# Leaving out eight dummy matmuls per round in a four-layer graph network

### Which function is being tuned?

```
h = relu(layernorm(x)); x = x + softmax(mask(((h @ W) @ h.T) * adj)) @ h          # attention
h = relu(layernorm(x)); x = x + heads(tanh((xt @ C @ xt.T) * adj) @ xt), xt = h @ W + b   # 8 heads of 16
h = relu(layernorm(x)); x = x + gru5(h), each layer: agg = (adj != 0).T @ (h @ weight[l]); h = gru_cell(agg, h)
h = relu(layernorm(x)); x = x + adj @ (h @ weight) + bias                          # convolution
```

### Which lines change?

The two functions and their eight calls are left out; all other work keeps its order, its banks and its waits.

```diff
-            def keep_warm(S, i):
-                pe.wait_ge(S.s_hat, 2 * i + 1)
-                after(pe, S.s_x3, GROUP * i)
-                pe.matmul(S.P[0][:, :, :], W0[:, :], S.HAT[:, :, :], start=True, stop=True)
-
-            def keep_warm_late(S, i):
-                pe.wait_ge(S.s_sc, 2 * QUADS * (i + 1))
-                pe.matmul(S.P[3][:, :, :], W0[:, :], S.HAT[:, :, :], start=True, stop=True)
...
                 at(turn_heads, second, n - 1, 0)
-                at(keep_warm_late, first, n - 1)
                 at(turn_heads, second, n - 1, 1)
-                at(keep_warm_late, second, n - 1)
-                at(keep_warm_late, first, n - 1)
                 at(turn_h2, first, n - 1)
-                at(keep_warm_late, second, n - 1)
                 at(gates_hidden, first, n - 1, 0)
...
                 at(gates_input, second, n - 1, 4)
-                at(keep_warm, first, n)
                 at(similarities, second, n)
-                at(keep_warm, first, n)
                 at(turn_e, first, n)
...
                 at(turn_e, second, n)
-                at(keep_warm, second, n)
-                at(keep_warm, second, n)
                 at(turn_ha, first, n, 1)
```

### What does the profiler show before the change?

One profiled execution on the slowest core, in us unless ns is written; L12 is line 12 of the kernel. 1 busy time (PEld: TensorE's weight loads), 2 busy tenths in 40 slices (PEclk: granted clock), 3 DMA queues, 4 the chain that ended last, 5 costly groups with the idle time before them and its releaser, 6 DMA issues. The chain is left out here.

```text
span 1800.2 us, 31454 instructions
## 1 busy us (share of the span) xinstructions
PE 1633.8 (91%) x10634; PEld 1223.1 (68%) x10634; DVE 1448.3 (80%) x3408; ACT 1222.9 (68%) x2368; POOL 689.2 (38%) x873
## 2 busy tenths in 40 slices
PE   4898998989989898998989989899998989989896
PEld 2576776857667586776867768576675867768575
DVE  3698787887878888787887878878787887878875
ACT  2758667586776767668676675867768686675853
POOL 1243442425434243342524424253343534425243
PEclk8999999999999999999999999999999999999998
DMA  2001000010100101000010100101001010000000
GB/s 83 19 1 42 7 30 19 1 41 6 36 10 6 35 6 41 6 17 29 0 41 6 31 16 0 41 6 41 6 11 30 6 41 6 23 24 1 13 1 12
DMA packets 57646, 35.54 MB, mean 20 GB/s; under 512 B 2944, under 2 KB 53376, under 8 KB 57600
## 3 DMA queue, kind: packets, MB, share of 16 engines
q1 hardware_dynamic: 55728, 33.76, 6.3%
q10 hardware_dynamic: 1872, 1.19, 0.2%
HBM read 26.48 MB, written 8.45 MB: 19 GB/s over the span
## 5 line engine op out<-in xcount | busy, mean ns | idle before, releaser
L917 POOL TENSOR_TENSOR HTL<-HT,HTH 128x512 fp32r<-128x512 f32 x160 | 206.2, 1289 | 394.2 <-DVE HTH L1135 306.0
L923 POOL TENSOR_TENSOR XN<-XT,HT 128x512 f32<-128x512 f32 x160 | 222.3, 1389 | 120.8 <-ACT XT L766 120.8
L902 POOL TENSOR_TENSOR VE<-MV,EPSILON 128x4 f32<-128x4 f32 x128 | 35.0, 273 | 566.3 <-DVE MV L1012 566.3
L763 ACT ACTIVATE XT<-P,BRZ 128x512 f32<-128x512 f32 x160 | 110.4, 690 | 171.6 <-PE P L543 171.4
L503 PE MATMUL P<-HTH,WHHH 128*128 128x512 f32 x480 | 215.1, 448 | 0.0
L504 PE MATMUL P<-HTH,WHHL 128*128 128x512 f32 x480 | 189.3, 394 | 0.0
L1108 DVE SCALAR_TENSOR_TENSOR T<-P,BHH,XT 128x512 f32<-128x512 f32 x160 | 119.0, 744 | 79.1 <-ACT XT L763 79.1
L748 ACT ACTIVATE SC<-SC 128x512 f32<-128x512 f32 x256 | 146.7, 632 | 48.8 <-DVE SC L1062 48.1
L522 PEld LDWEIGHTS P<-A,H 128*128 128x128 f32 x1280 | 164.2, 191 | 15.4 <-ACT H L776 3.5
L1062 DVE TENSOR_TENSOR SC<-P,ADJT 128x512 f32<-128x512 f32 x256 | 162.8, 684 | 11.9 <-PE P L465 11.9
L522 PE MATMUL P<-A,H 128*128 128x128 f32 x1280 | 168.9, 275 | 0.0
(11 more groups left out here) (117 smaller groups left out, 4205.4 us busy)
## 6 DMA issues: line engine op xcount, KB each, us to landing
XIN<-in_x SPq DMA_DIRECT2D x32, 256.0 KB, 2.8
ADJ<-in_adj SPq DMA_DIRECT2D x32, 256.0 KB, 2.8
CAP<-cap_dram SPq DMA_DIRECT2D x32, 256.0 KB, 3.2
out<-OUT SPq DMA_DIRECT2D x32, 256.0 KB, 2.3
SC<-in_w2t ACTq DMA_DIRECT2D x1, 320.0 KB, 3.5
SC<-in_wiht ACTq DMA_DIRECT2D x1, 192.0 KB, 3.8
SC<-in_whht ACTq DMA_DIRECT2D x1, 192.0 KB, 4.9
W<-in_w ACTq DMA_DIRECT2D x2, 64.0 KB, 4.8
```

What stands on the lines that cost most here:

```text
L917: pool.tensor_tensor(S.HTL[:, :, :], S.HT[:, :, :], S.HTH[:, :, :].bitcast(F32), ALU.subtract).then_inc(S.s_htl, 1)
L923: pool.tensor_tensor(S.ZH[:, :, :], S.ZG[:, :, :], S.HT[:, :, :], ALU.mult)\
```

### How fast was the old version?

| quantity | value |
|---|---|
| time, median of three runs | 1793.5 us (1792.66 to 1796.12) |
| span of the profiled execution | 1800.2 us |
| TensorE busy (matmul) | 1633.8 us, 91% |
| VectorE busy | 1448.3 us, 80% |
| ScalarE busy | 1222.9 us, 68% |
| GpSimd busy | 689.2 us, 38% |
| mean granted TensorE clock | 0.978 |
| records of L404 and L408 (the dummies) | 128 each, 63.5 and 62.9 us busy |

### What did the forecast say?

TensorE was taken to set the pace over most of a round. Per round 1.45 + 1.45 + 0.5 - 0.2 = 3.2 us, 51 us over 16 rounds, less a little for the pipeline's ends: 1842 us, range 1815 to 1870.

### Did it help?

Slower: a run takes 2.8% more time than it did.

The changed kernel takes 1843.08 us (1842.88 to 1849.32, four runs) against 1794.81 us (1792.66 to 1797.38, four runs): a ratio of 1.0275, 95% interval 1.0255 to 1.0294. Leaving out the dummies makes it slower by 48 us.

What follows compares the result with a forecast made beforehand.

Steps and rivals of the forecast that it cites:

- The dummies lie almost wholly off the path: The eight dummies, about 0.9 us each, stand where TensorE waits for ScalarE; leaving them out wins 0 to 0.4 us a round.
- the 0.2 us in the sum: Time won a round by leaving out the dummies, subtracted from the losses; the estimate was 0 to 0.4 us.
- The first GRU layer begins at half clock: After the sparse stretch without the four late dummies, 2.89 us low costs 1.45 us a round, on the path.
- 2.89 us as the length of a low stretch: Time at 0.50 granted clock after 500.00 to 503.76 us in the trace before, taken as each fall's length.
- 1.0 us of work ahead of the layer: TensorE work expected at 515.40 to 520.16 us without the four late dummies: about 4.56 - 4 x 0.9.
- The attention loses 1.45 us: A second fall at the softmax transposes, around 472 to 475 us, costs up to 1.45 us more, part hidden behind ScalarE and VectorE.
- 0.5 us more for longer low stretches: Term of 0.5 us a round in the sum, as a slow chain may prolong the fall at the softmax transposes.
- the second middle pair: Its absence around 472 to 475 us leaves the softmax transposes after a sparse stretch; a fall there costs up to 1.45 us.
- the low stretch that the prediction took as its example: After 500.00 to 503.76 us with 1.71 us of work, clock at 0.50 for 2.89 us although TensorE was busy.

### Why the prediction came out at the right time, and where its steps missed

**The main cause.** TensorE's granted clock falls to 1.2 GHz (0.50 of full speed) behind stretches that the dummies had filled. It stood there for 3.3 to 4.3 us of the GRU layers in each of the 14 rounds compared (the second to the fifteenth of each trace), and the GRU stretch grew from 59.57 to 61.16 us, 1.59 us a round. In the attention it fell in 13 of 14 rounds, and that stretch grew from 29.42 to 30.71 us, 1.29 us. With all eight dummies in place but only 16 columns in each the kernel took 1847.01 us, 1.0266 times the kernel before, where it is 1.0275 without dummies. With the late four alone put back (between the last heads and the first GRU layer) the GRU stretch returned to 59.57 us, and with the middle four alone (around the attention) the attention returned to 29.42 us.

**The dummies lie almost wholly off the path, so leaving them out wins 0 to 0.4 us a round: 0 was right, the 0.2 us in the sum was not there.** At full clock the attention takes 29.41 us without dummies and 29.42 with them, the heads (from their first matmul to the next GRU layer) 15.08 us both ways, the tail behind the GRU layers 3.79 us both ways. The dummies ran while TensorE waited for ScalarE.

**The first GRU layer begins at half clock and loses 1.45 us: right, and a little small.** I had read 2.89 us as the length of a low stretch; the stretches beside it, at 0.97 and 0.95, held the rest, and whole ones measure 3.41 us. The term measured 1.59 us. Taking off 0.9 us for each dummy had left 1.0 us of work ahead of the layer; 1.52 us in 4.68 us were left, and the clock fell all the same. The GRU layers keep TensorE busy nearly all the time, so almost all of what half a clock loses is lost.

**The attention loses 1.45 us and 0.5 us more for longer low stretches, part of it hidden: the mechanism right, the two terms together too large.** They measured 1.29 us for 1.95. The clock was low there for 3.41 us in 3 of the 14 rounds, for about 7 us in 10 and in one not at all, so longer low stretches did come. One of 3.41 us cost 0.85 us (29.41 to 30.26 us), about 7 us cost 1.52 us (30.93). The likely reason is that TensorE also waits there, with 22.67 us of work in 29.41 us at full clock. Only the pair on either side of the second slot's similarities matters: with that pair alone left out the attention took 30.09 us on average, with the other pair alone left out 29.42. The prediction put this fall down to the second middle pair, but the dummy that it read, 0.78 us ahead of the softmax transposes, belongs to the first, which is this one.

**The step that failed: the sum left the heads out.** A fall at their start had cost about 1.3 us (16.39 for 15.08 us) in 12 of 14 rounds before the change; the low stretch that the prediction took as its example is one of these. The sum left them as they were. They do not stay so. With the late dummies alone missing no round of the 14 had this fall, with the middle ones alone missing 4 had it, though the work of TensorE in the last microseconds ahead of it is the same. So each four alone costs little. Without the late four the GRU layers lose 1.38 us a round and the heads give back 1.08; without the middle four the attention loses 0.81 us and the heads give back 0.77. By the runs that is 9.1 us and 6.4 us, where the terms of the sum would have put the late four at 1.45 x 16 = 23 us and the middle four at 1.95 x 16 = 31 us, two and a half and nearly five times too much. All eight together cost 48 us, as then the clock still falls in the heads in 10 of 14 rounds and gives back only 0.19 us a round.

**That the total came out within 1 us is in part luck.** By the traces a round grew by 1.59 + 1.29 - 0.19 = 2.70 us (rounded), not 3.2: the sum was too high by 0.66 us in the attention and 0.19 us in the heads, and too low by 0.14 us in the GRU layers and by the 0.2 us that was not won. By the runs it is 48.3 / 16 = 3.0 us, more than by the traces, because the profiled execution of the kernel before was longer than its timed runs. Why it was longer was not traced for those four; in ten later runs of the kernel before, times of 1795.67 to 1801.56 us went with granted clocks of 0.981 to 0.978.

The Trainium skill, "TensorE: Matmul & The Clock Gate", Part 1, says that the slow clock is the default and activity releases it; the traces agree, with 0.50 behind sparse stretches and 1.00 again after 3.41 us of nearly dense work at the GRU layers' start. The list "Why this matters for your kernels" on the same page of the Trainium skill warns of idle gaps between bursts of matmuls; here the gaps came in pieces: the longest single one ahead of a GRU fall was 2.25 us, and before the change a fall came behind 1.71 us of work in 3.76 us, with gaps of up to 1.05 us.

What stays open: what decides, from round to round, whether the same sparse stretch ahead of the heads ends in a fall. The traces suggest that it depends on where the clock fell earlier, as the share of such rounds changed from 12 of 14 to none or 4 when only dummies elsewhere were left out; why was not tried.

### What carries over to other kernels?

Idle time of TensorE in front of a dense stretch is not free: look at the granted clock of the stretch that follows, and price it there, since half a clock costs most where TensorE has no slack (1.5 us for 3.41 us in the GRU layers, 0.85 us in the attention). Work without a reader that fills such a wait can pay for itself, if it ends before the result waited for arrives: eight matmuls a round of 512 columns saved 48 us here, eight of 16 columns nothing. Falls are not independent, so measure such fillers together and one by one, and compare stretch by stretch, not only the total.

### What did the runs show of the hardware that was not expected?

- Falls trade places. Removing fillers in one place took away a fall elsewhere: heads 16.18 us on average before, 15.10 us without the late four, with the same instructions in the attention ahead of them.
- Matmuls of 16 columns with their full weight loads did not hold the clock: with eight of them a round it fell in the GRU layers and in the attention in all 14 rounds (mean round 112.04 us, 111.65 without any).
- Low stretches measured 3.41 us or 6.83 us inside the rounds; in the kernel without dummies nearly all of the longer ones came in the attention, where TensorE itself still waited.
